# Another order for the weight loads and the weight preparation at the start of a four-layer graph network

**Profile.** The page is one execution under the profiler, slowest core; times in us unless marked ns, Lnnn a source line. Parts: engine busy times, 40 slices in busy tenths (PEclk is TensorE's granted clock), DMA queues, the critical chain, the costliest instruction groups (busy, mean ns, idle before and its releaser), DMA issues.

```text
span 1191.5 us, 29171 instructions
## 1 busy us (share of the span) xinstructions
PE 1126.7 (95%) x10416; PEld 950.4 (80%) x10416; DVE 921.4 (77%) x2223; ACT 594.2 (50%) x1266; POOL 572.9 (48%) x731
## 2 busy tenths in 40 slices
PE   4689999999999999999999999999999999999875
PEld 3577888888888888888888888888888888888754
DVE  4776787778878877887877788787778878787865
ACT  2336454464645446464554646455464655546331
POOL 2405538273553826355382635538263563826341
PEclk9899999999999999999999999999999999999997
DMA  7010102001010200101010010201001020100000
GB/s 230 24 28 1 46 1 68 1 24 45 18 49 0 66 0 22 44 13 53 0 60 6 22 44 3 63 0 53 14 22 44 0 66 0 28 21 28 2 23 18
DMA packets 52868, 37.24 MB, mean 31 GB/s; under 512 B 28181, under 2 KB 47706, under 8 KB 52826
## 3 DMA queue, kind: packets, MB, share of 16 engines
q1 hardware_dynamic: 51816, 36.14, 10.0%
q10 hardware_dynamic: 1010, 0.53, 0.3%
HBM read 28.27 MB, written 8.39 MB: 31 GB/s over the span
## 4 chain that ended last, share of the span: by engine, by line
PE 90%; DVE 5%; ACT 2%; POOL 1%; issue 1%; DMA 1%; SPq 0%; POOLq 0%; DVEq 0%; ACTq 0%
PE bank L1016 22%; PE bank L1018 21%; PE bank L1017 20%; PE bank L1087 3%; PE bank L1120 3%; PE bank L1156 2%; PE bank L1213 2%; PE bank L1194 2%; PE bank L1098 2%; PE bank L1287 2%; PE bank L1251 2%; DVE oT_lo L705 2%; PE bank L1077 1%; PE bank L1277 1%; PE bank L1241 1%; PE bank L1175 1%
## 5 line engine op out<-in xcount | busy, mean ns | idle before, releaser
L527 POOL TENSOR_TENSOR prob<-prob,srec 128x512 f32<-128x512 f32 x64 | 71.5, 1117 | 148.5 <-DVE srec L824 148.5
L465 POOL TENSOR_SCALAR var<-mv 128x2 f32<-128x2 f32 x128 | 28.7, 224 | 221.1 <-DVE mv L775 221.1
L782 DVE TENSOR_SCALAR x<-x,mv,rstd 128x256 f32<-128x256 f32 x256 | 118.9, 522 | 3.8 <-POOL rstd L468 3.3
L586 ACT ACTIVATE v<-bank 64x256 f32<-64x256 f32 x256 | 96.5, 377 | 17.7 <-PE bank L1018 15.4
L771 DVE BATCH_NORM_STATS2 stats<-x 128x6 f32<-128x256 f32 x256 | 96.4, 418 | 4.4
L475 POOL TENSOR_TENSOR bhT<-hT,be 128x512 f32<-128x512 f32 x16 | 18.3, 1142 | 162.3 <-PE bank L1165 162.3
L468 POOL TENSOR_TENSOR rstd<-var,negh 128x2 f32<-128x2 f32 x128 | 91.0, 711 | 10.7
L532 POOL TENSOR_TENSOR prob<-prob,mix 128x512 f32<-128x512 f32 x64 | 86.6, 1354 | 6.0 <-POOL prob L527 1.9
L912 DVE TENSOR_TENSOR hT_lo<-r,hT_hi 128x512 fp32r<-128x512 f32 x64 | 69.8, 1091 | 22.2 <-ACT hT_hi L629 22.0
L1016 PE MATMUL bank<-wo_hi,oT_hi 128*128 128x256 f32 x256 | 74.7, 292 | 9.2 <-DVE oT_lo L705 9.2
L574 ACT ACTIVATE qT<-bank 128x512 f32<-128x512 f32 x64 | 38.3, 599 | 82.8 <-PE bank L1018 82.8
(11 more groups left out here) (202 smaller groups left out, 3699.5 us busy)
## 6 DMA issues: line engine op xcount, KB each, us to landing
xTin<-in_x_t SPq DMA_DIRECT2D x32, 256.0 KB, 2.8
xin<-in_x SPq DMA_DIRECT2D x16, 512.0 KB, 3.6
out_x<-x SPq DMA_DIRECT2D x32, 256.0 KB
adjA<-in_adj SPq DMA_DIRECT2D x16, 128.0 KB, 2.6
adjB<-in_adj_t SPq DMA_DIRECT2D x32, 64.0 KB, 3.0
adjC<-in_adj_t SPq DMA_DIRECT2D x32, 64.0 KB, 2.3
r<-in_wqkv SPq DMA_DIRECT2D x2, 512.0 KB, 9.4
x<-in_wqkv SPq DMA_DIRECT2D x1, 512.0 KB, 12.2
```

What stands on the lines that cost most here:

```text
L527: pool.tensor_tensor(rows_of(u), rows_of(u), srec[:, k, :].rearrange("p (h a) -> p h a", a=1) .broadcast_to([P, 2 * HP, N]), ALU.mult).the ...
L586: ins = act.activation(v[e * N:(e + 1) * N, i, gr, :, :], src[gr * N:(gr + 1) * N, e], ACT.Copy)
L782: ins = dve.tensor_scalar(x[:, t, :], x[:, t, :], mv[layer][:, t, 0:1], rstd[layer][:, t:t + 1], ALU.subtract, ALU.mult)
```

**Timings so far.**

| | us |
|---|---|
| median of 3 runs | 1194.5 (1194.45 to 1195.33) |
| the profiled execution | 1193.29 |
| its span, from first to last instruction | 1191.5 |
| busy in the span: TensorE | 1126.7 (95%) |
| busy in the span: VectorE | 921.4 (77%) |
| busy in the span: ScalarE | 594.2 (50%) |
| busy in the span: GpSimd | 572.9 (48%) |

**Reference program.**

```python
x = _layernorm(x + attention(x, adj, W_qkv, W_out, b_out))      # softmax + 0.33*adj + 0.33*exp(-adj)
x = _layernorm(x + mean_graph_conv(x, adj, W))                  # relu([x, adj@x / deg] @ W.T)
x = _layernorm(x + hypergraph_block(x, adj, W1, b1, gamma, beta, W2, b2))
x = _layernorm(x + gated_graph(x, adj, Wqk, bqk, Wl, bl, Wr, Wd, bd))
```

**Change tried.** Raw q and raw k swap their rooms in the buffer `r`. ScalarE issues the loads of k and then q ahead of its eight others; SP loads the input first, then the three constants, then v and W_out. VectorE splits k, then q, then v, and TensorE's first k waits for one split weight and q for two. W1 and W2 get semaphores of their own. The parts of `other_weights` move: W1's split behind the first group's mask step, the scaling of W2 behind its mask product, the rest of W2 with the mean layer's weight and W_qk behind `pv` 1, and the three parts of b2 and of the adjacency's first row join the preparation of W_l and W_r behind `scale0` 1. `w2_sums` moves from the first `out0` to the first `turnp`. Nothing is added or removed, apart from waits. The diff, cut to its core:

```diff
-        raw_q, raw_k, raw_v = r[:, 0:2, :], r[:, 2:4, :], lent(flat(xl[1][:, :, :]), C, HID)
+        raw_k, raw_q, raw_v = r[:, 0:2, :], r[:, 2:4, :], lent(flat(xl[1][:, :, :]), C, HID)
...
@@ block.sync
-            sp.dma_start(mcst[:, :], mrow_c).then_inc(early_in, 16)
-            sp.dma_start(ident[:, :], ident_c).then_inc(early_in, 16)
-            sp.dma_start(onesf, ones3_c).then_inc(early_in, 16)
             load(0, None, None)
-            for i, w in enumerate((raw_q, raw_k, raw_v)):
-                sp.dma_start(w, wqkv[i].rearrange("(c k) n -> k c n", k=P)).then_inc(qkv_in[i], 16)
+            sp.dma_start(mcst[:, :], mrow_c).then_inc(early_in, 16)
+            sp.dma_start(ident[:, :], ident_c).then_inc(early_in, 16)
+            sp.dma_start(onesf, ones3_c).then_inc(early_in, 16)
+            sp.dma_start(raw_v, wqkv[2].rearrange("(c k) n -> k c n", k=P)).then_inc(qkv_in[2], 16)
             sp.dma_start(raw_o, w_out.rearrange("(c k) n -> k c n", k=P)).then_inc(wo_in, 16)
             load(1, 0, None)
-            matrix(raw_1, w1_t)
+            matrix(raw_1, w1_t, w1_in)
             sp.wait_ge(weights_ready, 1)
-            matrix(raw_2, w2_t)
+            matrix(raw_2, w2_t, w2_in)
@@ block.scalar
+            for i, w in ((1, raw_k), (0, raw_q)):
+                act.dma_start(w, wqkv[i].rearrange("(c k) n -> k c n", k=P)).then_inc(qkv_in[i], 16)
             act.dma_start(gam[:, :], gamma_c).then_inc(bias_in, 16)
@@ block.vector
-            for k, (pair, src) in enumerate(((wq, raw_q), (wk, raw_k), (wv, raw_v))):
+            for k, (pair, src) in ((1, (wk, raw_k)), (0, (wq, raw_q)), (2, (wv, raw_v))):
                 dve.wait_ge(qkv_in[k], 16)
                 split_weight(pair, src)
...
                 if i == 0:
-                    dve.wait_ge(weights_in, 16 * 8)
+                    dve.wait_ge(w1_in, 16)
                     split_weight(w1, raw_1)
+                if i == 1:
+                    dve.wait_ge(w2_in, 16)
                     dve.wait_ge(bias_in, 16 * 8)
...
-                    dve.wait_ge(zero_ready, 6)
-                    bias_parts(b2row[:, 0:D], 0, D)
-                if i == 1:
-                    split_weight(wm, raw_m)
-                    split_weight(wqk, raw_qk)
                 if i == 2:
-                    three_parts([row0p[:, :, k] for k in range(3)], row0, gmat[:, 0, 0:T * GRP],
-                                gT[:, 0, 0:T * GRP])
...
                     split_weight([half[:, :, 0:D] for half in w2], raw_2)
+                    dve.wait_ge(weights_in, 16 * 6)
+                    split_weight(wm, raw_m)
+                    split_weight(wqk, raw_qk)
                 if i == 3:
...
                     split_weight(wlr, raw_lr)
+                    dve.wait_ge(zero_ready, 6)
+                    bias_parts(b2row[:, 0:D], 0, D)
+                    three_parts([row0p[:, :, k] for k in range(3)], row0, gmat[:, 0, 0:T * GRP],
+                                gT[:, 0, 0:T * GRP])
@@ steps of VectorE that call it, first group only
             def pv(g, i):
-                if isinstance(g, int) and g == 0 and i < 2:
-                    other_weights(i)
+                if isinstance(g, int) and g == 0 and i == 1:
+                    other_weights(2)
             def mask(g, i):
+                if isinstance(g, int) and g == 0:
+                    other_weights(0)
             def mixmat(g, i):
+                if isinstance(g, int) and g == 0:
+                    other_weights(1)
             def norm0(g, i):
-                if isinstance(g, int) and g == 0 and i == 0:
-                    other_weights(2)
@@ block.tensor
             def proj(name, w, g, i):
-                    pe.wait_ge(weights_ready, 1 if name == "q" else 2)
+                    pe.wait_ge(weights_ready, 1 if name == "k" else 2)
             def turnp(g, i):
+                if isinstance(g, int) and g == 0 and i == 0:
+                    w2_sums()
             def out0(g, i):
                 if isinstance(g, int) and g == 0 and i == 0:
-                    w2_sums()
                     pe.wait_ge(weights_ready, 4)
             def y1(g, i):
-                    pe.wait_ge(weights_ready, 6)
+                    pe.wait_ge(weights_ready, 7)
```

More of the change, by code:

```diff
@@ L254, in flat @@
             return ap.rearrange("p t n -> p (t n)")
-        raw_q, raw_k, raw_v = r[:, 0:2, :], r[:, 2:4, :], lent(flat(xl[1][:, :, :]), C, HID)
+        raw_k, raw_q, raw_v = r[:, 0:2, :], r[:, 2:4, :], lent(flat(xl[1][:, :, :]), C, HID)
         raw_o, raw_m, raw_1 = xl[2][:, :, :], yw[:, :, :], lent(flat(xl[0][:, :, :]), C, HID)
-        raw_2, raw_lr = lent(flat(raw_q), HC, D), lent(flat(raw_k), HC, D)
+        raw_2, raw_lr = lent(flat(raw_k), HC, D), lent(flat(raw_q), HC, D)
         raw_qk = lent(flat(hT0[:, :, :]), C, D)
@@ L272, in graph_layers @@
         t_full = ctx.enter_context(nc.semaphore("t_full"))
+        w1_in = ctx.enter_context(nc.semaphore("w1_in"))
+        w2_in = ctx.enter_context(nc.semaphore("w2_in"))
         w2_scaled = ctx.enter_context(nc.semaphore("w2_scaled"))
@@ L402, in _, with matrix @@
             load(0, None, None)
-            def matrix(dst, src):
-                sp.dma_start(dst, src.rearrange("(c k) n -> k c n", k=P)).then_inc(weights_in, 16)
-            for i, w in enumerate((raw_q, raw_k, raw_v)):
-                sp.dma_start(w, wqkv[i].rearrange("(c k) n -> k c n", k=P)).then_inc(qkv_in[i], 16)
+            sp.dma_start(mcst[:, :], mrow_c).then_inc(early_in, 16)
+            sp.dma_start(ident[:, :], ident_c).then_inc(early_in, 16)
+            sp.dma_start(onesf, ones3_c).then_inc(early_in, 16)
+            def matrix(dst, src, landed=weights_in):
+                sp.dma_start(dst, src.rearrange("(c k) n -> k c n", k=P)).then_inc(landed, 16)
+            sp.dma_start(raw_v, wqkv[2].rearrange("(c k) n -> k c n", k=P)).then_inc(qkv_in[2], 16)
             sp.dma_start(raw_o, w_out.rearrange("(c k) n -> k c n", k=P)).then_inc(wo_in, 16)
             load(1, 0, None)
-            matrix(raw_1, w1_t)
+            matrix(raw_1, w1_t, w1_in)
             sp.wait_ge(weights_ready, 1)
-            matrix(raw_2, w2_t)
+            matrix(raw_2, w2_t, w2_in)
             matrix(raw_m, w_mean_t)
```

**Predicted.** The prediction took TensorE, 90% of the chain, as the bound. Its terms, 3.3 - 2.5 + 12.0 - 3.4 - 0.4, gave 9.0 us gained and a median of 1185.5 us, with a range from 1181 to 1190.5.

**Effect.** The edit saved 0.75% of the run time.

The changed kernel takes **1185.4 us** in the median (1184.85 to 1186.44), beside 1194.9 us (1194.45 to 1195.53) for the kernel before on the same chip: a ratio of 0.9925, 95% interval 0.9913 to 0.9937, or 9.5 us faster. 1185.5 and a gain of 9.0 were forecast. The profiled execution took 1184.85 us with a span of 1182.8, 8.7 less than before's.

A forecast was written before the change was run, and what follows sets the result against it.

The forecast's parts named there:

- clock term: Near the second group's mask: the new TensorE wait may bring another half-clock stretch; loss of 0.4 us, between 0 and 1.6.
- What bounds it: Whole kernel: TensorE is 90% of the chain that ended last, so an earlier TensorE start is carried whole to the end.
- The start: Up to the first softmax shift: earlier k and q loads bring it from 31.88 to 28.6, a gain of 3.3 us.
- GpSimd beside VectorE: First group: GpSimd's work slows VectorE beside it, as the mask operation's 2.49 us against 0.33 in the second group.
- The W2 sums: Ahead of the first transposes: 16 matmuls take 3.5 us, 0.97 of it in an existing wait; 2.5 us lost.
- VectorE between the output products: From first low part to second output product: VectorE needs 13.2 us instead of 25.2, saving 12.0 us.
- contention term: Between the output products: VectorE loses 2.0 us, between 0 and 2.5, beside GpSimd's split of the next input.
- The mask: Before the second group's mask: 3.7 us more preparation on VectorE, of which 3.4 us are lost.
- Late loads: Rival at the start: ScalarE's issues end near 10, input and w1 come 3.5 us later; 1189 us, chance 0.14.
- slower: Rival at the start: ScalarE's ten issues all block behind its two half-megabyte loads; 1200.6 us, chance 0.06.
- Nothing: Rival before the first shift: new waits hold VectorE about 9 us, as if w1 landed at 30; 1194 us, chance 0.05.
- More gain: Rival: shift at TensorE's bound, GpSimd's split no hindrance, no clock lost; 3.1 us more, 1182.4 us, chance 0.15.

The follow-up runs named there:

- e3: The changed kernel with the three small constants put back ahead of the input on SP's queue; 1185.6 us.
- e5: The changed kernel with the W2 sums put back at the first output product; 1186.6 us.
- e9: The changed kernel with the splits of wm and W_qk moved from in front of the first residual add to behind the first scaling; 1183.3 us.
- e6: The changed kernel with the parts of b2 and of the adjacency's first row moved behind the group's first scaling; 1179.9 us.
- e1: The kernel before with only the change's loads, their order and the splits of k, q and v; 1190.9 us.
- e2: The changed kernel with loads, their order and the q, k, v splits undone, leaving only the moved preparation and W2 sums; 1188.6 us.
- e7: The changed kernel with the splits of wm and W_qk moved behind the last softmax row sum; 1184.7 us.
- e10: e6 with the splits of wm and W_qk also put behind the first scaling, as in e9; 1180.1 us.
- e4: As e3, but k and q are loaded from SP's queue, in front of v, instead of ScalarE's; 1187.2 us.

**Why the prediction was right, step by step.**

The forecast time is 0.1 us from the median and the forecast gain, 9.0, is 0.5 from the measured one. That is closer than the steps are: in two of them errors cancel, and the clock term had the wrong sign. The mechanism was right in the main; that the sum agrees this well is in part luck.

- **What bounds it.** Right. The gain made in the first 90 us is carried to the end almost whole (9.3 to 8.7), and the chain is still TensorE for 90%.
- **The start, 3.3: measured 3.1,** out of two errors. The first matmul came at 13.12, not 11.9. The step that failed is "the three constants that VectorE waits for first come behind the input, again in time": they were in time, just (the last landed at 9.54, and with 0.28 for the two casts as in e3 and 2.0 for k's split k would have been ready at 11.8), but then the second cast fell beside GpSimd's low half and took 1.30. The low half itself ended at 11.08, 0.8 earlier than taken, as ScalarE's ten issues ended at 5.6. So q's product started at 15.82 instead of 15.0. Against that stands that VectorE's new work ahead of the shift cost nothing, not 0.7: w1's split ran right behind the mask operation from 22.32, the scaling of W2 ended at 28.2, and the shift at 28.80 waited 0.59 us for TensorE, 12.98 behind q's start (12.86 before).
- **GpSimd beside VectorE.** The mask operation took 2.48 us again, beside GpSimd's add (19.75 to 22.24), and e3's low half shows the other side, 3.73 for 2.49. This is the Trainium skill's exclusion ("SBUF — State Buffer", "Who interferes with whom"). The same section exempts an operation of VectorE with at most one input in SBUF outside the two-port modes, and the trace agrees: beside GpSimd's split of the next input (44.41 to 46.92) the copy of a bank took 0.41, as before, and the W2 correction, one of whose inputs is a bank, 1.21. The prediction charged these operations too.
- **The W2 sums, -2.5: measured -2.3,** at the full clock, 3.45 us for all 16. Right as a date of the transposes, wrong as a cost: in e5, with the sums later, the time is no shorter.
- **VectorE between the output products, +12.0: measured +11.9,** out of two errors. The contention term was 2.0; one cast of 0.81 instead of 0.17 us is all that shows. So part 2 took 7.4 us, not 9.0. In place of that stood a wait that the sum lacked: the third value product cannot start until the residual add has freed its bank (1.56 us), and then ScalarE's copy of the result holds VectorE's low parts for another 1.07. e9 shows the first by moving it.
- **The mask, -3.4: measured -3.7,** the whole of what was put in front of it; TensorE's wait is 3.31. e6 shows that this term was avoidable.
- **Clock, -0.4: measured about +0.3.** This is the step with the wrong sign. The second output product ran at the full clock (1.00 from 58 to 60) where before's ran at 0.50: +1.6. The mask wait is followed by 0.50 from 72 to 74, as the step feared: -1.3. The prediction had only the loss. In e6, without the wait, the same stretch is at 1.00, and the 1.3 us come back, as e6's expectation had them.
- **Rivals.** *Late loads* and *slower* fell with ScalarE's issues: ten in 4.9 us, 0.49 each, none blocked behind the big loads. *Nothing* fell with e1 and e2, and w1's split began at 22.32, not behind 30. *More gain* was right that GpSimd's split hardly hinders and that the shift is at TensorE's bound; the first was taken back by the wait for the bank, the second by the later start.

**What to carry to other kernels.**

Ahead of the first full round, list for each idle stretch of the busy helper engine what ends it, and move one-time work there, not merely "later": in front of a mask that TensorE waits for, the 3.7 us of small preparation cost 4.7 us more in the traces (3.4 up to the next layer's product and 1.3 of clock behind it) than in the 3.3 us in which VectorE waited for TensorE. When a step is brought forward, follow the buffers it writes to their last reader as well as the data it reads; the wait for a freed bank was the one missing from the sum. An earlier start is worth what the next date in line allows: in these runs three ways to bring something forward (the first matmul in e3, the transposes in e5, the splits in e7) moved a date and not the end.

**What was not expected of the hardware.**

- **Half speed at the start that the clock row does not show.** TensorE's first 128x512 matmuls come every 0.43 us, later ones every 0.23, while the granted clock of the same windows reads 1.00 (14 to 16 us in the changed kernel). The row only fills a gap there: the trace's first record of the granted clock, 1.00, begins at 16.53 in the changed kernel and at 17.81 in e3, with the first of the faster matmuls; and 0.43 us is also the spacing behind the mask wait (71.69 to 73.95 us), where the clock is recorded as 0.50. From the first matmul to that record it took 3.2 us in before, 3.4 in the changed kernel, 2.8 in e9, 4.9 in e6, 5.3 in e3, 6.1 in e1 and 6.2 in e10, though TensorE did the same work without a pause. The code up to there is the same in the changed kernel, e6, e9 and e10. By an estimate from the spacing, 2.5 us more at half speed (e3 against e9) cost 1.2, enough to hide an improvement of the start in one execution. Why it differs was not settled.
- **The same wait, another clock.** Ahead of the first output product TensorE waited 2.26 us in the changed kernel and 2.25 in e9; behind it the clock was 0.50 from 44 to 50 us in the one and 1.00 in the other. In the changed kernel this cost nothing, since VectorE's add ended later anyway. In e9, where the add came early, it could have: its profiled execution lies 2.2 us or more below the other four, with a mean granted clock of 0.989 against 0.987. That this stretch makes the difference is likely, but those four have no trace.
- **The same two loads landed 4.1 us behind their issue from ScalarE's queue and 9.7 from SP's,** with 335 GB/s against 237 in the same early microseconds (e3, e4). Whether the second queue or the transfers ahead of them and beside them made it, was not separated.
- **The slow shrinking of the gain** from 9.3 to 8.9 us over fifteen groups, in code that did not change, was not explained. It is not a fixed part of the change: in e9 and e10 the gain stays level (11.45 to 11.54 and 10.29 to 10.36).
